# Two graph-attention layers: VectorE compares 4 instead of 6 of the 16 groups of each chunk in the last batch's second layer

### Which function is being tuned?

```python
f = (jnp.einsum('bni,oi->bno', node_feats, W) + b).reshape(B, N, H, c)
s_src = jnp.einsum('bnhc,hc->bnh', f, a_src)
s_dst = jnp.einsum('bnhc,hc->bnh', f, a_dst)
logits = leaky_relu(s_src[:, :, None, :] + s_dst[:, None, :, :], ALPHA)
logits = jnp.where(adj_matrix[..., None] == 1, logits, NEG_INF)
probs = softmax(logits, axis=2)
out = jnp.einsum('bijh,bjhc->bihc', probs, f).reshape(B, N, H * c)
# layer:  x = x + gat(relu(layernorm(x)), adj)
```

### Which lines change?

In kind "B" VectorE makes the comparisons of groups 0, 4, 8 and 12, the first of each head, and no longer those of 0, 1, 4, 7, 10 and 13. ScalarE makes the other 12 instead of 10. The lists in `compared` set which engine compares a group, the order of ScalarE's comparisons between its evictions, and the slot of `cmp` that a group uses. Nothing else is changed; kinds "A" and "AB" are as they were.

```diff
     AB_GROUPS = [0, 1]
-    B_GROUPS = [0, 1, 4, 7, 10, 13]
+    B_GROUPS = [0, 4, 8, 12]
     LEAD = 4
```

### What does the profiler show before the change?

One profiled execution on the slowest core, in us unless ns is written; L12 is line 12 of the kernel. 1 busy time (PEld: TensorE's weight loads), 2 busy tenths in 40 slices (PEclk: granted clock), 3 DMA queues, 4 the chain that ended last, 5 costly groups with the idle time before them and its releaser, 6 DMA issues. The chain is left out here.

```text
span 2472.0 us, 55957 instructions
## 1 busy us (share of the span) xinstructions
PE 2242.0 (91%) x22198; PEld 1997.5 (81%) x22198; DVE 1941.4 (79%) x3342; ACT 1570.3 (64%) x3162; POOL 971.0 (39%) x1293
## 2 busy tenths in 40 slices
PE   4998999989999899999999899998999989995776
PEld 3776988868887788878898698886888778884765
DVE  1558788788886888877888778878888688886997
ACT  4106666776665866667667666677666586664674
POOL 2111344514544154432544244451454415441466
PEclk9998999999999999999999899999999999998899
DMA  7761254324443144431443224442444314300110
GB/s 130 91 76 23 35 83 78 59 44 75 75 67 50 36 74 76 64 61 31 74 74 55 58 36 82 83 59 39 76 74 66 52 36 66 57 19 26 32 36 23
DMA packets 196580, 145.12 MB, mean 59 GB/s; under 512 B 142944, under 2 KB 144096, under 8 KB 196320
## 3 DMA queue, kind: packets, MB, share of 16 engines
q1 hardware_dynamic: 177888, 107.98, 18.3%
q0 software_dynamic: 18432, 33.56, 16.1%
HBM read 191.50 MB, written 50.66 MB: 98 GB/s over the span
## 5 line engine op out<-in xcount | busy, mean ns | idle before, releaser
L613 ACT ACTIVATE shared<-Rb,w 128x512 int8<-128x512 f32 x1728 | 1080.0, 721 | 333.2 <-DVE shared L1084 327.7
L802 PE MATMUL accA<-S,shared 128*128 128x257 f32 x4096 | 968.9, 389 | 37.0 <-DVE shared L1012 33.4
L802 PEld LDWEIGHTS accA<-S,shared 128*128 128x128 f32 x4096 | 768.0, 193 | 140.6 <-DVE shared L1012 40.9
L820 PE MATMUL accB<-Sw,shared 128*128 128x130 f16 x7680 | 749.0, 220 | 49.5 <-DVE shared L1088 45.4
L826 PE MATMUL accB<-Sv,shared 128*128 128x130 f16 x7680 | 749.4, 220 | 0.0
L1012 DVE SCALAR_TENSOR_TENSOR shared<-Rb,w,mask 128x512 f32<-128x512 f32 x512 | 446.1, 885 | 253.3 <-PE accA L802 239.2
L820 PEld LDWEIGHTS accB<-Sw,shared 128*128 128x128 fp8e4 x7680 | 521.1, 98 | 106.6 <-issue 75.0
L446 POOL TENSOR_TENSOR shared<-shared 128x520 f32<-128x520 f32 x128 | 165.3, 1291 | 953.3 <-ACT shared L658 940.4
L826 PEld LDWEIGHTS accB<-Sv,shared 128*128 128x128 fp8e4 x7680 | 514.6, 98 | 0.0
L1088 DVE TENSOR_TENSOR shared<-shared,mask 128x512 uint32<-128x512 uint32 x512 | 416.7, 814 | 10.4
L1084 DVE TENSOR_TENSOR shared<-shared,mask 128x512 uint32<-128x512 uint32 x432 | 324.6, 751 | 60.6 <-ACT shared L613 54.3
(11 more groups left out here) (97 smaller groups left out, 1669.0 us busy)
## 6 DMA issues: line engine op xcount, KB each, us to landing
Rb<-R_dram SPq DMA_DIRECT2D x152, 256.0 KB, 3.3
adj_bytes<-in_adj POOLq DMA_DIRECT2D x128, 256.0 KB, 5.3
xb<-in_x SPq DMA_DIRECT2D x32, 512.0 KB, 3.9
out<-xb SPq DMA_DIRECT2D x32, 512.0 KB, 2.8
mask<-adj_bytes SPq DMA_TRANSPOSE x128, 4.4
shared<-in_W SPq DMA_DIRECT2D x2, 256.0 KB, 3.0
R_dram<-R_rows SPq DMA_DIRECT2D x8, 32.0 KB, 1.8
a_cols<-in_a SPq DMA_DIRECT2D x8, 0.2 KB, 10.7
```

Source lines behind the costliest of these rows:

```text
L613: last = nc.scalar.activation(cmp[:, slot, jj // 2, of_pair(jj % 2, 0, CI)], Rb[:, h, :], ACT.Sign, bias=w[1][:, JG * g + jj, h:h + 1], sc ...
L802: last = nc.tensor.matmul(accA[:, k, 0:F + 1], tiles[:, j % RING, k * P:(k + 1) * P], S0[:, j, 0:F + 1], start=j == 0, stop=j == NJ - 1)
L820: nc.tensor.matmul(acc[:, bank, col:col + NP], bits[:, g % BRING, 1, jj // 2, of_pair(jj % 2, k * P, P)], Sw[:, j, h, :, :].rearrange("p a ...
```

### What were the times without the change?

| what | value |
|---|---|
| time, median of 3 runs (range) | 2476.73 us (2473.46 to 2477.2) |
| the profiled execution: time / span | 2473.74 us / 2472.0 us |
| busy over the span: PE, VectorE (DVE), ScalarE (ACT), GpSimd (POOL) | 91%, 79%, 64%, 39% |
| VectorE busy, 2360 to 2400 us | 19.65 and 19.50 of 20 us each |
| ScalarE busy, 2360 to 2400 us | 10.69 and 15.37 of 20 us each |
| eviction of head 2 (L658), the four chunks of kind "B" | 2322.57, 2365.84, 2409.12, 2452.39 us |

### Did it help?

The edit hardly moved the run time (+0.19%).

The changed kernel takes 2482.51 us (median), the kernel before 2477.8 us in the same runs: a ratio of 1.0019, 95% interval 1.001 to 1.0028, about 4.7 us slower. The profiled executions have spans of 2472.0 and 2482.5 us, 10.5 us apart, but 5.8 us of that lie ahead of kind "B", where the programs do not differ (the execution profiled before was a quick one of its kernel, and the one after the slowest of its twelve): ScalarE's first comparisons of kind "B" start at 2277.18 us before and at 2282.96 us after. From there to the end it is 194.8 us before and 199.5 us after, 4.7 us more, as in the medians. Kind "B" before thus lasted about 195 us, not 185.

What follows compares the result with a forecast made beforehand. VectorE looked like the bound, but ScalarE's uncovered stall and then GpSimd's chain would pace a chunk: 15.7 + 29.0 + 0.8 - 0.8 + 1.1 = 45.8 us against 43.27. Three repeats of +2.5 us gave 2484 us, range 2475 to 2490.

Steps and rivals of the forecast that it cites:

- the way to 45.8 us a chunk: Kind "B", one chunk: 15.7 + 29.0 + 0.8 - 0.8 + 1.1 = 45.8 us, against 43.27 now.
- the first term: Chunk's start: with six groups instead of four ahead, head 0's eviction moves from 9.80 to about 15.7 us after head 3's.
- the second: After head 0's eviction: three steps from eviction to eviction at 9.66 us, paced by GpSimd, 29.0 us.
- GpSimd's chain: GpSimd's work between evictions, said to set the pace from head 0's eviction on, at 9.66 us a step.
- The first chunk: Kind "B"'s first chunk has no such stall before it and should take what it took.
- slower by over 0.2%: Whole kernel: outcome given 0.62, against 0.24 for within 0.2% and 0.14 for faster by over 0.2%.
- the three repeats: Kind "B"'s chunks after the first: each to take 2.5 us more, +7.5 us in all.
- The strongest way to the other side: GpSimd's steps shrink to 8 us, VectorE's saving counts fully: four chunks of about 4.1 us, 2460 us; faster had 0.14.

### Why was the prediction right about the direction and near in size?

**The main cause.** Group 1 of each chunk moved from VectorE to ScalarE. ScalarE runs its program in order, and in front of the new chunk's comparisons stands the eviction of the old chunk's head 3, which waits until GpSimd has done with the one buffer `num`: 8.5 us before, 6.6 us after. Before, VectorE compared groups 0 and 1 itself and so worked through that wait. After, it has only group 0, and then waits 5.1 us for group 1. With group 1 alone moved the last two repeats of a chunk took 44.92 and 44.93 us (the one ahead of them 44.49 us), nearly as long as with the whole change (44.96 us), against 43.27 us before; with group 1 alone given back a chunk took 43.74 us. With the eviction put behind the comparisons of two groups of the next chunk, and the change kept, a chunk took 41.67 us and the kernel 2473.38 us, 4 us less than the kernel before (ratio 0.9982, 95% interval 0.9972 to 0.9991).

The table has one chunk of each profiled execution (us; "later" is behind the next chunk's first two groups):

| VectorE compares | head 3's eviction | us a chunk | VectorE busy | VectorE waits |
|---|---|---|---|---|
| 0, 1, 4, 7, 10, 13 (before) | as before | 43.28 | 42.37 | 0.2 |
| 0, 4, 8, 12 (after) | as before | 44.96 | 37.01 | 7.2 |
| 0, 1, 4, 8, 12 | as before | 43.74 | 39.87 | 3.1 |
| 0, 4, 7, 10, 13 | as before | 44.92 | 38.50 | 5.7 |
| 0, 4, 8, 12 | later | 41.67 | 37.88 | 3.1 |
| 0, 1, 4, 7, 10, 13 | later | 43.04 | 42.28 | none |

In each row busy time and waits make up the chunk but for about 0.7 us of small gaps. VectorE is busy for less time in every row with fewer groups; what decides is how much of it comes back as waiting for ScalarE.

**Right: VectorE is busy 98% of a chunk and yet relieving it alone does not help, because its own groups 0 and 1 cover ScalarE's stall.** The prediction said 2484 us (2475 to 2490) and some 8 us of VectorE's waiting at a chunk's start; measured were 2482.51 us and 7.2 us of waiting a chunk, 6.5 us of them at its start. That these two groups covered the stall shows in the kernel before with the later eviction: ScalarE's wait for GpSimd fell from 8.5 to 2.5 us, and a chunk still took 43.04 us, nearly no gain.

**Wrong in its terms: the way to 45.8 us a chunk.** Measured were 44.96 us. That the sum came so near is in part luck, since two errors partly cancelled: the first term measured 3.5 us less than predicted and the second 2.6 us more.
- The prediction put six groups (1, 2, 3, 5, 6, 7) before head 0's eviction and had it 15.7 us after head 3's eviction, 16.8 us with that eviction's own 1.1 us. ScalarE's program has five there: in the first head it runs only 3 groups ahead, not 4, so group 7 comes behind. Measured from start to start: 2395.36 - 2382.03 = 13.33 us.
- From there GpSimd's chain was to set the pace, with three steps from eviction to eviction of 9.66 us each, 29.0 us in all. Measured were 31.6 us, and only the step from head 2's to head 3's eviction ends with GpSimd; it takes 7.83 us. The steps from head 0 to 1 and from 1 to 2 take 13.88 and 9.92 us, and their evictions start with no idle time ahead of them: ScalarE's own comparisons lead up to them, with 0.73, 1.86 and 1.37 us of waits for buffers that VectorE frees. They were not paced by GpSimd before either, at 13.35 and 9.38 us.
- VectorE was to lose at most 4.6 us of work a chunk, the eight comparisons taken from it. It lost 5.36 us, but its comparisons account for only 1.0 us of that (12.1 to 11.1 us a chunk), since those that stayed rose from 565 to 758 ns; the rest came from its ANDs and XORs, which got shorter.
- The first chunk was to take what it took before, and took 0.9 us more; the tail, left out of the sum, took 1.2 us less.

**Undecided: slower by over 0.2%, which had 0.62.** The ratio of 1.0019 lies just under that line, and its interval of 1.001 to 1.0028 reaches over it; the three repeats gave 1.69 us each, not 2.5.

**The strongest way to the other side** was that GpSimd's steps shrink to 8 us and VectorE's saving counts in full, about 4.1 us a chunk. The one step that waits for GpSimd did shrink, to 7.83 us, and the chunk still grew: ScalarE's wait, 6.6 us, was still in front of group 1. Even with the later eviction only 1.6 us a chunk were won over the kernel before, since VectorE still waited 3.1 us a chunk. What a still later eviction or a second `num` would give is not known.

**Open.** With group 1 given back to VectorE the kernel took 43.74 us a chunk, 0.47 us more than before, though VectorE still made one group fewer; the waits of 2.05 and 0.51 us before groups 2 and 3 account for most of its 3.1 us, but how the two choices of the later groups (7, 10, 13 or 8, 12) compare when nothing waits at the chunk's start was not measured by itself.

### What carries over to other kernels?

An engine that is 98% busy may be the bound, and relieving it alone may still not help: ask what the engine that takes over the work waits for in its program order, and whether the work to be moved fills exactly that wait. Count the position of each moved item in the other engine's program, event by event, before summing durations. Where an in-order engine has a wait on a third engine in front of ready work, change the order together with the split of the work. Here neither paid alone: the later eviction alone gave 0.2 us a chunk, the new split alone cost 1.7 us, and the two together gave 1.6 us.

### What did the runs show of the hardware?

The same four comparisons of a group on VectorE took 1.67 to 3.49 us. In kind "B" of all six kernels a group beside which GpSimd ran no step took 1.67 or 1.68 us, and every group of 2.09 us or more ran beside steps of GpSimd. In the changed kernel a group that started 0.1 us after the first of GpSimd's seven steps took longest, and the three steps shown kept within 0.03 us the time that they have beside an idle VectorE; VectorE's line, and then GpSimd's:

```profile
2365.74 3.49 DVE L1064 TENSOR_SCALAR c<-Rb,w 128x512 uint8<-128x512 f32 x4
```

```profile
2365.64 1.15 POOL L446 TENSOR_TENSOR shared<-shared 128x520 f32<-128x520 f32 x1 [6.21 <-ACT shared L658]
2366.97 0.62 POOL L449 TENSOR_TENSOR shared<-shared,R 128x260 f32<-128x260 f32 x1 [0.18 <-POOL shared L446]
2367.77 0.75 POOL L452 TENSOR_TENSOR shared<-shared 128x260 f32<-128x260 f32 x1 [0.18 <-POOL shared L449]
```

In the kernel before the comparisons of a group could run at 1.67 us beside GpSimd, and then GpSimd's steps were the slow ones; VectorE's line, and then GpSimd's of that stretch:

```profile
2371.46 1.67 DVE L1064 TENSOR_SCALAR c<-Rb,w 128x512 uint8<-128x512 f32 x4
```

```profile
2370.01 0.97 POOL L452 TENSOR_TENSOR shared<-shared 128x260 f32<-128x260 f32 x1 [0.18 <-POOL shared L449]
2371.18 0.44 POOL L454 TENSOR_SCALAR denB<-shared 128x4 f32<-128x4 f32 x1 [0.20 <-POOL shared L452]
2371.81 1.36 POOL L456 TENSOR_TENSOR denB<-denB,minus_one 128x4 f32<-128x4 f32 x1 [0.18 <-POOL denB L454]
```

Beside an idle VectorE, at the kernel's end, these three steps take 0.73, 0.23 and 1.04 us. Over a chunk the mean comparison on VectorE rose from 565 to 758 ns while GpSimd's busy time fell from 27.00 to 23.14 us. VectorE's comparisons so took 11.1 us a chunk, against 12.1 us for half as many again before; its 16 XORs fell from 15.6 to 13.0 us. GpSimd's shorter times are how the step from head 2's to head 3's eviction came down from 9.66 to 7.83 us: GpSimd's seven steps in it took 7.1 us before and 5.3 us after, added up from the timelines. The Trainium skill, page "SBUF — State Buffer", section "Who interferes with whom", says that VectorE and GpSimd share one pair of ports, that where VectorE runs in a 2-port mode, which `tensor_scalar` can enter when its operands allow it, the engine that issues first has the pair for its whole instruction, and that the other is blocked; so which of two is slowed depends on the order of issue. No run here shows the mode or the ports. The trace agrees in that either engine can be the slow one (3.49 us against 1.67 us, 0.44 us against 0.23 us); the order instruction by instruction was not followed.
